# Row maxima of two attention heads by one VectorE instruction over two PSUM banks, in a stack of attention layers on eight cores

## The edit

In the three context layers without a mask, VectorE skips the even heads' entries in its order; at the odd head's entry it waits for both heads' scores and takes both row maxima by one instruction over banks 2 and 3 (112 x 2 x 375 in, 112 x 2 out), then raises `s_max` by 2. TensorE's and ScalarE's programs stay as they are: TensorE still waits for k - 1 reductions before head k. The wait for the negated maxima of the unit before moves from entries 0 and 8 to entries 1 and 9.

```diff
@@ class Layer @@
         self.NS = H // self.G
+        self.paired = self.cross and not self.masked
@@ VectorE's program @@
+                elif st == "S" and y.paired:
+
+                    if k % 2 == 0:
+                        continue
+                    dve.wait_ge(*sg.after("s_psum", un, k + 1))
+                    if k % (y.NS // 2) == 1 and prev:
+                        dve.wait_ge(*sg.after("neg_max", prev, k // (y.NS // 2) + 1))
+                    dve.reduce_max(mx[:, k - 1:k + 1], PS[0:S, 2:4, 0:y.KEYS], AX.X).then_inc(sg["s_max"], 2)
                 elif st == "S":
                     dve.wait_ge(*sg.after("s_psum", un, k + 1))
                     if k % (y.NS // 2) == 0 and prev:
```

## The program it belongs to

```python
q = q.reshape(B, T, NUM_HEADS, HEAD_DIM)
k = k.reshape(B, T_ctx, NUM_HEADS, HEAD_DIM)
v = v.reshape(B, T_ctx, NUM_HEADS, HEAD_DIM)
scores = jnp.einsum('bqhd,bkhd->bhqk', q, k) * SCALE     # 112 queries x 375 keys, per head
probs = jax.nn.softmax(scores, axis=-1)                  # subtracts each row's maximum
out = jnp.einsum('bhqk,bkhd->bqhd', probs, v).reshape(B, T, C)
return residual + (out @ Wo.T + bo)
```

## Baseline

| | before |
|---|---|
| time, median of 3 | 894.72 us (893.55 to 896.76) |
| the profiled execution: time of its slowest core, as span | 888.6 us (cores 876.9 to 888.6) |
| TensorE matmul busy | 707.6 us, 80% |
| TensorE weight load busy | 620.3 us, 70% |
| VectorE busy | 538.8 us, 61% |
| ScalarE busy | 438.0 us, 49% |
| row maxima of unmasked context heads (L1103) | 192 instructions, 67.9 + 34.0 us |
| score matmuls of step S (L1304), all layers | 384, 128.0 us |

### Profiler output for the unedited kernel

The page is one execution under the profiler, slowest core; times in us unless marked ns, Lnnn a source line. Parts: engine busy times, 40 slices in busy tenths (PEclk is TensorE's granted clock), DMA queues, the critical chain, the costliest instruction groups (busy, mean ns, idle before and its releaser), DMA issues. The chain is left out here.

```text
span 888.6 us, 15899 instructions; the slowest of 8 cores (876.9 to 888.6 us)
## 1 busy us (share of the span) xinstructions
PE 707.6 (80%) x5746; PEld 620.3 (70%) x5746; DVE 538.8 (61%) x1571; ACT 438.0 (49%) x939; POOL 80.7 (9%) x82
## 2 busy tenths in 40 slices
PE   0559779887796859999999977677779888878696
PEld 0457667776585649999999966556669677766575
DVE  5636647785676566655555465466657375776544
ACT  3324545543362556554545436355575364466554
POOL 4410100031010000000000022010001011110000
PEclk9878878997798969999999978688899588789899
DMA  5588454457646044143341006883111546675100
GB/s 158 189 166 172 82 101 96 122 147 177 145 85 119 1 126 146 53 117 112 114 150 48 1 18 166 199 193 88 24 38 36 135 88 139 142 176 111 21 1 21
DMA packets 87148, 93.87 MB, mean 106 GB/s; under 512 B 56488, under 2 KB 81440, under 8 KB 83616
## 3 DMA queue, kind: packets, MB, share of 16 engines
q1 hardware_dynamic: 86096, 91.87, 43.2%
q10 hardware_dynamic: 976, 1.00, 0.4%
HBM read 72.50 MB, written 20.35 MB: 104 GB/s over the span
## 5 line engine op out<-in xcount | busy, mean ns | idle before, releaser
L1304 PE MATMUL psum<-kS,qS 128*112 128x376 f32 (+1 forms) x384 | 128.0, 392 | 79.1 <-DMA qS<-q_scratch 34.0
L1304 PEld LDWEIGHTS psum<-kS,qS 128*112 128x112 f32 x384 | 69.3, 206 | 98.8 <-issue 38.9
L1330 PE MATMUL psum<-qS,kS 128*125 128x224 f32 (+1 forms) x448 | 102.0, 320 | 11.4 <-DVE qS L1119 5.1
L1330 PEld LDWEIGHTS psum<-qS,kS 128*125 128x125 f32 (+1 forms) x448 | 80.9, 209 | 30.3 <-DVE qS L1119 9.8
L1103 DVE TENSOR_REDUCE L2mx<-psum 112x1 f32<-112x375 f32 x128 | 67.9, 540 | 55.2 <-PE psum L1304 54.5
L181 PE MATMUL psum<-MOEw2H,MOEhH 128*112 128x256 f32 x288 | 81.1, 282 | 2.0 <-DVE x_all L1566 2.0
L181 PE MATMUL psum<-MOEw2L,MOEhH 128*112 128x256 f32 x288 | 80.9, 281 | 0.0
L181 PE MATMUL psum<-MOEw2H,MOEhL 128*112 128x256 f32 x288 | 80.8, 281 | 0.0
L999 ACT ACTIVATE L0P<-psum 125x448 f32<-125x448 f32 (+1 forms) x112 | 58.4, 547 | 37.9 <-PE psum L1330 20.3
L1470 ACT ACTIVATE MOEhf<-psum 128x448 f32<-128x448 f32 x72 | 39.8, 553 | 68.4 <-PE psum L181 64.4
L999 ACT ACTIVATE L2P<-psum 125x448 f32<-125x448 f32 (+1 forms) x112 | 58.4, 547 | 22.8 <-PE psum L1330 18.1
(11 more groups left out here) (266 smaller groups left out, 1872.5 us busy)
## 6 DMA issues: line engine op xcount, KB each, us to landing
kS<-k_scratch SPq DMA_DIRECT2D x32, 376.0 KB, 6.4
w1f<-ffn_w_dram SPq DMA_DIRECT2D x9, 1024.0 KB, 8.7
w2f<-ffn_w_dram SPq DMA_DIRECT2D x9, 1024.0 KB, 4.9
qS<-q_scratch SPq DMA_DIRECT2D x48, 168.0 KB, 3.8
k_scratch<-L0kHL SPq DMA_DIRECT2D x32, 188.0 KB
kS<-k_scratch SPq DMA_DIRECT2D x32, 188.0 KB, 7.6
k_scratch<-L2kHL SPq DMA_DIRECT2D x32, 188.0 KB
attn_w<-attn_w_dram SPq DMA_DIRECT2D x5, 1024.0 KB, 8.1
```

Of the source, the lines that this page charges most:

```text
L1304: ins = pe.matmul(PS[0:S, 2 + k % 2, n * y.KP:(n + 1) * y.KP], qS[:, un.par, h // 2, h % 2, :], kS[:, un.par, h // 2, 0:y.KP], start=n == ...
L1330: ins = pe.matmul(PS[0:y.KS, k % 2, 2 * S * n:2 * S * (n + 1)], kS[:, un.par, j, kt * y.KS:(kt + 1) * y.KS], qS[:, un.par, j, :, :], start ...
```

## A guess before measuring

VectorE was taken as no bottleneck on average; TensorE works in order, waiting for stacked queries from the DMA (34.0 us) and, less, for maxima. Sum: 15 + 2 - 3 = +14 us, to 908 us, range 894 to 924.

## Timing with the edit

New time over old: 1.0273, so slower.

The kernel after takes 919.38 us (median of 5) against 894.72 us before: ratio 1.0273, 95% interval 1.0235 to 1.0312, so it is slower by about 24.4 us. The ratios here compare fast executions alone: in a few executions of every kernel the cores of one die, or of both, ran at a lower clock and took longer. The profiled execution of the kernel after has cores of 899.7 to 920.1 us; its own time was 921.94 us, so the time exceeds the span of the slowest core by only about 2 us (2 to 4 us in every execution with both on record). The kernel before was profiled in another execution than those that were timed, and its 888.6 us are that execution's, not 894.72 us less 6 us outside the span. Differences between the two profiled executions therefore come out some microseconds larger than the 24.4 us.

A forecast was written before the change was run, and what follows sets the result against it.

The forecast's parts named there:

- What VectorE saves: One VectorE reduction fewer per pair of heads, 96 in all: about 0.1 us each, 9 us busy time, 3 reaching the end.
- the exchange: Banks 2 and 3 of the scores no longer alternate: 0.45 us more per pair, 43 us at most, 15 remaining.
- The 18.5 us: TensorE's idle time before score matmuls that the L2 maxima end, read as its waits for maxima: 18.5 us.
- the sum: Whole kernel: 15 us for lost bank alternation, plus 2 for later last reductions, minus 3 saved on VectorE: +14 us.
- The rival: Lost alternation hidden behind key-side matmuls and DMA waits, VectorE's 9 us partly coming through: 889 us; chance of faster 0.13.
- 2 us: On VectorE, the last reduction before each negated maximum ends 0.4 us later, 24 times; 2 us of it counted.

## Review

### Why the direction was right and the size too small

**Main cause.** The slowdown comes from both PSUM banks of the scores being held until one reduction of 0.94 us over the two is done. TensorE can then write no further head, and VectorE can read none until both are there. TensorE's waits for the maxima rose from 6.6 to 48.1 us on one core (core 3). Averaged over the eight cores of the profiled executions, TensorE's idle time rose by 15.7 us (175.5 to 191.2) and its busy time for the same matmuls by 13.5 us (707.2 to 720.7). With two ordinary reductions in place of the paired one, but both waiting for both heads and both banks released together, the kernel took 920.74 us, ratio 1.0245 to before, against 1.0273 for the change itself. With the paired instruction shortened to 0.55 us it took 900.12 us, ratio 1.0026; VectorE had less work there too, but with the old work and a joint hold of 0.54 us the ratio was also only 1.0087. The length of the joint hold decides it.

**Direction.** The prediction said that the two banks would no longer alternate, and that this would cost more than fewer instructions save. That held: 919.38 us against 894.72, forecast 908 in a range of 894 to 924.

**What VectorE saves.** Predicted: 750 columns in 0.95 us, 9 us of busy time in all, 3 of them reaching the end. Measured: 0.934 us, and the maxima's durations fell by 12.2 us in sum (101.9 to 89.7). VectorE's whole busy time on core 3 fell by only 3.8 us (538.8 to 535.0), since single reductions overlapped their neighbours before; against two ordinary reductions at the same place (543.2 us) it fell by 8.2 us, which is the price that the prediction had used for every pair. So the 9 us of busy time were too many for the kernel as it stood. No part of the saving is seen in the time: with two ordinary reductions (1.00 us a pair) the ratio was 1.0245, with the paired one 1.0273, which the intervals do not tell apart. Even 38.8 us less busy time on VectorE (538.8 to 500.0 on core 3), with the shortened instruction, brought no time below before. VectorE's load was not what bounded these layers. From 542 ns for 375 columns and 939 ns for 750 (medians) follow 1.06 ns a column and about 145 ns that each instruction pays once. The Trainium skill, VectorE: DVE Perf Modes, section The TRN2 errata, states 120 + FD cycles (FD being the columns) at 0.96 GHz for a VectorE instruction from PSUM to SBUF without a faster mode. By that page the estimates are 516 and 906 ns; the trace's 542 and 939 ns are a little longer and decide. The saving by pairing is thus one fixed part, and most of a long reduction is its columns.

**What the exchange costs.** Predicted: 0.45 us more for each of 96 pairs, 43 us at most, of which 15 remain. On core 3 the waits for the maxima rose by 41.5 us, waits for stacked queries, keys and issue shrank from 68.3 to 42.3 us, and 15.5 us are left; the idle time of all eight cores rose by 15.7 us on average. The mechanism is as said, including what the shorter waits for data absorb. That both sizes agree so closely is in part luck. TensorE waited 57 times for the maxima of 96 pairs, 0.84 us each on average, and not 0.45 us at every one; where scores were slow to come, a pair took 2.47 us instead of the 1.5 forecast. The 15 us were chosen and not worked out. The 18.5 us that the prediction read as TensorE's waits for maxima hold those of the weight loads too; its matmuls waited 6.0 us for them.

**The term that was missing.** The step that was too small is the sum's assumption that everything but the waits keeps its duration. For the same 5746 matmuls TensorE's busy time rose on every core of the profiled execution, by 5.3 to 21.6 us and 13.5 on average; the sum had nothing for it. On core 3 it rose from 707.6 to 729.2 us, 15.1 us of it in the unmasked context layers, where the granted clock fell from 0.80 to 0.74 and from 0.86 to 0.78: more of the time was granted at 1.2 GHz and less at 2.4 GHz, in stretches in which TensorE now pauses at most pairs. While the granted clock was 0.50, from 596 to 601 us of the kernel after, a score matmul of 376 columns lasted 0.52 and 0.66 us; at 1.00 in the kernel before, from 588 to 593 us, one lasted 0.33 us. The metric takes the slowest core, so a core with such a loss sets it.

The clock is lower with the long joint hold in every execution that the ratio of the change compares: the mean granted clock of the eight cores was 0.871 to 0.874 in the four of the change itself, against 0.877 to 0.884 in 24 of the kernel before on two chips. With two ordinary reductions and the same long hold it was 0.869 to 0.878. With a hold of about half a microsecond it was 0.878 to 0.883. On a single core the fall is not steady: on core 7 the clock in the unmasked context layers went 0.80 to 0.83, 0.88 to 0.86 and 0.81 to 0.85, with about the same waits for the L2 and L3 maxima (38.1 us), and 6.9 us of its longer span lie in the masked layers, at 0.86 after 0.88. No run changed the clock alone, so how much of the 24.4 us is the clock's stays open.

**How the waits add up.** The first idea behind the experiments, that the joint hold alone does nearly all of it, fell. With the old single reductions and only the joint hold on TensorE's side the ratio was 1.0087; with both reductions waiting for both heads but released one by one 1.0084; both conditions at once gave 1.0245. In the first two TensorE gets the bank it wants next about 0.5 us after the odd head's scores, in the last after 1.0 us. The second half microsecond costs more than the first, but not because the waits for data are used up: on core 3 they still shrank, from about 56 us in the first two to 42.2 in the last. What sets the last apart is that both halves of TensorE's time rise. In the first two, by the means over eight cores, its idle time was 8 to 9 us above before and its busy time 4 to 5 us; in the last 16.4 and 7.3 us, and in the change itself 15.7 and 13.5 us. These are single profiled executions, so the split is rough.

**Moving the reduction within VectorE's order** was not in the prediction. Alone, with single reductions and bank 2 released after the first, it cost a ratio of 1.0051: by its new place the even head's reduction stands behind other work of VectorE.

**The rival.** The prediction's other side was 889 us, with the exchange hidden behind other work and VectorE's relief coming through. Neither came. With the two heads' score matmuls put back to back in TensorE's order, and the other work after both, the paired kernel took 905.36 us, ratio 1.0119: even then 38.9 us of waits for the maxima remain. More than half of the loss is back all the same, and mostly as TensorE's busy time (708.5 us on average, from 720.7).

The prediction also counted 2 us because the last reduction before each negated maximum ends later; this was not measured by itself.

### What to carry to other kernels

Before merging two instructions that empty two alternating buffers, count the buffers left to the producer meanwhile: with two banks and one instruction over both, none is left, and the producer waits for the whole read and the consumer for the whole write. Compare the fixed part that is saved (here about 0.1 us a pair) with the time by which the release of the next wanted bank moves (here up to 0.94 us). Putting the producer's other work between one pair and the next brought more than half of the loss back here, but not all; that merging pays with banks to spare is to be expected and was not run. When new pauses come in on TensorE, allow for its own work growing longer too: here its busy time grew by 13.5 us and its idle time by 15.7 us, on average over the cores. The Trainium skill, PSUM — Partial Sum Buffer, section Summary, advises to read one bank while a matmul writes a different one; the time after shows what it costs when no different one is left.

### What the runs showed of the hardware

One VectorE reduction runs over two PSUM banks with their gap between the heads at the pace of one bank: 939 ns for 2 x 375 columns, and 547 ns for 2 x 187 against 542 ns for 1 x 375. A first rise of TensorE's waits for the maxima on core 3 by 16 to 27 us (from 6.6 us to 23.0 to 33.1 us) cost the program only 2 to 8 us. From the joint hold of 0.54 us (33.1 us of waits, ratio 1.0087) to the two kernels that hold both banks for about 1 us (48.1 and 52.0 us), 15 to 19 us more of waits cost 14 to 17 us more.

Short pauses of TensorE went with a lower granted clock: 0.871 to 0.874 as the mean of eight cores after, 0.877 to 0.884 before, and 13.5 us more busy time for the same 5746 matmuls.
